# Strassen's seven block products for gate and up of three chunk pairs in a macaron transformer layer

## What was changed

Gate and up of the pairs 3, 4 and 5 are taken as a 2 x 2 block product: the blocks of the weights are two chunks by two halves of the model width, those of the tokens are the two halves of the width by two halves of the sequence. Seven block products of 256 tokens (products 1 to 7, for gate "g" and up "u") and block sums (Winograd's form of Strassen's algorithm) stand in for the eight of the plain product. VectorE makes the sums of the weight blocks (`sums`) from the raw panels, for a pair while the pair ahead of it is computed; the sums of the tokens are made once. They are split into high and low parts like all else. The sums of products are made partly by accumulation in PSUM, partly by copies of ScalarE and additions of VectorE. The order of the products among the down products, the order of the panel stream and the engines that make the low parts change with it. Since the Strassen pairs' weights lie in buffers of their own, the second FFN starts with pairs 6 and 1, whose gate and up weights are still there, and loads the down panel of pair 1 again in attention round 0; before it held 5 and 6.

```diff
...
+WINO = [3, 4, 5]
+WINO_CHUNKS = [2 * p + e for p in WINO for e in range(2)]
+PLAIN = [c for c in range(NC) if c not in WINO_CHUNKS]
+MIX = [("g", 1), ("u", 1), ("g", 6), ("u", 6), ("g", 7), ("u", 7), ("g", 5), ("u", 5), ("g", 2), ("u", 2),
+       ("g", 4), ("u", 4), ("g", 3), ("u", 3)]
+
+
 FFN1_START = [("gu", 0), ("gu", 1), ("gu", 2), ("d", 0)]
-FFN1_STEP = [([("gu", c + 3)] if c + 3 < NC else []) + ([("d", (c + 1) // 2)] if c % 2 and c < NC - 1 else [])
-             for c in range(NC)]
-for step, panel in zip(range(6, 13), [("k", 0), ("q", 0, 0), ("q", 0, 1), ("v", 0), ("o", 0, 0), ("o", 0, 1)]):
-    FFN1_STEP[step].append(panel)
+FFN1_STEP = {0: [("gu", 3)], 1: [("gu", 4), ("d", 1)], 2: [("gu", 5)], 3: [("gu", 6), ("d", 2)], 5: [("gu", 7)],
+             6: [("gu", 8), ("gu", 9), ("d", 3)], 8: [("gu", 10), ("gu", 11), ("d", 4)],
+             10: [("d", 5), ("gu", 12), ("gu", 13), ("k", 0), ("d", 6), ("q", 0, 0), ("q", 0, 1)],
+             12: [("v", 0), ("o", 0, 0)], 13: [("o", 0, 1)]}
...
+    if i == 0:
+        values = [("d2", 1)]
...
-PAIRS2 = [NPAIR - 2, NPAIR - 1] + list(range(NPAIR - 2))
-HELD2 = [(NPAIR - 2) % 2, (NPAIR - 1) % 2]
+PAIRS2 = [NPAIR - 1, 1, 0] + list(range(2, NPAIR - 1))
+HELD2 = [(NPAIR - 1) % 2, 1]
...
-LOW_ON_DVE = ({("gu", 1), ("d", 0)} | {("o", g, 1) for g in range(1, NG - 2)} |
+LOW_ON_DVE = ({("gu", 1), ("d", 0)} | {("gu", 2 * p + 1) for p in WINO} | {("d", 3), ("d", 4), ("d", 6), ("q", 0, 1)} | {("o", g, 1) for g in range(1, NG - 2)} |
               {("gu2", s, 1) for s in range(3, NPAIR)} | {("d2", s) for s in range(2, NPAIR)})
...
+
+            def whole(n, out):
+                tokens = slice(2 * P * n, 2 * P * (n + 1))
+                pool.wait_ge(n_hi_done, rows_to(2 * n + 1))
+                pool.wait_ge(n_lo_done, rows_to(2 * n + 1))
+                pool.tensor_tensor(out[:, :, :], f(n_hi[:, :, tokens]), f(n_lo[:, :, tokens]), ALU.add).then_inc(n_full, 1)
+
+            def s12_low(pair):
+                b = WINO.index(pair) % 2
+                pool.wait_ge(sums_high_done, made_before(pair, 2) + 1)
+                pool.tensor_tensor(s12_lo[b][:, :, :, :, :], s12[:, :, :, :, :], f(s12_hi[b][:, :, :, :, :]),
+                                   ALU.subtract).then_inc(s12_low_done, 1)
+
+            low(("gu", 2))
+            for c in range(NC):
+                for panel in FFN1_STEP.get(c, []):
+                    if panel == ("gu", 2 * WINO[1]):
+                        pool.wait_ge(t_low_done, 2)
                     low(panel)
+                if c < 2:
+                    whole(c, (n_early, n_late)[c])
+                elif c == 5:
+                    s12_low(WINO[0])
+                elif c // 2 + 1 in WINO[1:] and c % 2 == 0:
+                    s12_low(c // 2 + 1)
...
+
+            def sums_high(pair, which):
+                b = WINO.index(pair) % 2
+                if WINO.index(pair) >= 2:
+                    act.wait_ge(mixed_done, made_before(pair - 1, len(MIX)))
+                act.wait_ge(sums_done, made_before(pair, 4) + (2, 4)[which])
+                if which == 0:
+                    act.copy(s12_hi[b][:, :, :, :, :], s12[:, :, :, :, :]).then_inc(sums_high_done, 1)
+                else:
+                    act.copy(s4_hi[b][:, :, :, :], s4[:, :, :, :]).then_inc(sums_high_done, 1)
+
...
+            def mix_unit(pair, panels):
+                following = pair + 1 if pair + 1 in WINO else None
+
+                act.wait_ge(mixed_done, mixed(pair, "g", 1))
+                act.copy(mix_y("g"), mix_x("g")).then_inc(mix_copied, 1)
+                act.wait_ge(mixed_done, mixed(pair, "u", 1))
+                act.wait_ge(h_done, 2 * pair)
+                act.copy(mix_y("u"), mix_x("u")).then_inc(mix_copied, 1)
+                high(panels[0])
+                act.wait_ge(mixed_done, mixed(pair, "g", 6))
+                act.copy(silu_pair[:, 1, EARLY], mix_y("g")).then_inc(mix_copied, 1)
+                act.wait_ge(mixed_done, mixed(pair, "u", 6))
+                act.copy(up_late[:, EARLY], mix_y("u")).then_inc(mix_copied, 1)
+                act.wait_ge(mixed_done, mixed(pair, "g", 7))
+                act.copy(silu_pair[:, 1, LATE], mix_z("g")).then_inc(mix_copied, 1)
+                act.wait_ge(mixed_done, mixed(pair, "u", 7))
+                act.copy(up_late[:, LATE], mix_z("u")).then_inc(mix_copied, 1)
+                high(panels[1])
+                if following:
+                    sums_high(following, 0)
+                    if panels[2][0] == "gu":
+                        high(panels[2])
+                    sums_high(following, 1)
+                else:
+                    high(panels[2])
+                act.wait_ge(mixed_done, mixed(pair, "g", 4))
+                act.activation(silu_pair[:, 0, EARLY], mix_x("g"), ACT.Silu).then_inc(mix_silu_done, 1)
+                act.wait_ge(mixed_done, mixed(pair, "g", 3))
+                act.activation(silu_pair[:, 0, LATE], mix_y("g"), ACT.Silu).then_inc(mix_silu_done, 1)
+                act.wait_ge(mix_added, made_before(pair, 4) + 3)
+                act.activation(silu_pair[:, 1, :], silu_pair[:, 1, :], ACT.Silu).then_inc(mix_silu_done, 1)
+                for c in (2 * pair, 2 * pair + 1):
+                    act.wait_ge(h_done, c + 1)
+                    act.copy(h_hi[c % HELD][:, :], hf[c % 2][:, :]).then_inc(h_hi_done, 1)
+                for panel in panels[2 if following and panels[2][0] != "gu" else 3:]:
...
+            def sums(pair):
+                first, second = (raw[NUMBER["gu", 2 * pair + e] % RING][:, :].rearrange("p (m k n) -> p m k n", m=2, k=KT)
+                                 for e in range(2))
+                done = made_before(pair, 4)
+                dve.wait_ge(raw_in[NUMBER["gu", 2 * pair] % RING], 16 * (NUMBER["gu", 2 * pair] // RING + 1))
+                dve.wait_ge(raw_in[NUMBER["gu", 2 * pair + 1] % RING], 16 * (NUMBER["gu", 2 * pair + 1] // RING + 1))
+                if WINO.index(pair):
+                    dve.wait_ge(s12_low_done, WINO.index(pair))
+                dve.tensor_tensor(s12[:, 0, :, :, :], second[:, :, 0:2, :], second[:, :, 2:, :],
+                                  ALU.add).then_inc(sums_done, 1)
+                dve.wait_ge(sums_done, done + 1)
+                dve.tensor_tensor(s12[:, 1, :, :, :], s12[:, 0, :, :, :], first[:, :, 0:2, :],
+                                  ALU.subtract).then_inc(sums_done, 1)
+                dve.tensor_tensor(second[:, :, 0:2, :], first[:, :, 0:2, :], second[:, :, 0:2, :],
+                                  ALU.subtract).then_inc(sums_done, 1)
+                dve.wait_ge(sums_done, done + 2)
+                dve.tensor_tensor(s4[:, :, :, :], first[:, :, 2:, :], s12[:, 1, :, :, :],
+                                  ALU.subtract).then_inc(sums_done, 1)
+
+            def s4_low(pair):
+                b = WINO.index(pair) % 2
+                dve.wait_ge(sums_high_done, made_before(pair, 2) + 2)
+                dve.tensor_tensor(s4_lo[b][:, :, :, :], s4[:, :, :, :], f(s4_hi[b][:, :, :, :]),
+                                  ALU.subtract).then_inc(s4_low_done, 1)
...
+            def mix_tokens():
+                b11, b21 = n_early[:, 0:2, :], n_early[:, 2:, :]
+                b12, b22 = n_late[:, 0:2, :], n_late[:, 2:, :]
+                t1, t2, t3, t4 = (t_full[:, n, :, :] for n in range(4))
+                dve.wait_ge(n_full, 2)
+                dve.tensor_tensor(t1, b12, b11, ALU.subtract).then_inc(tokens_mixed, 1)
+                dve.wait_ge(tokens_mixed, 1)
+                dve.tensor_tensor(t2, b22, t1, ALU.subtract).then_inc(tokens_mixed, 1)
+                dve.tensor_tensor(t3, b22, b12, ALU.subtract).then_inc(tokens_mixed, 1)
+                dve.wait_ge(tokens_mixed, 2)
+                dve.tensor_tensor(t4, b21, t2, ALU.subtract).then_inc(tokens_mixed, 1)
...
+            def mix_unit(pair):
+                copies, silus, adds = made_before(pair, 6), made_before(pair, 3), made_before(pair, 4)
+                following = pair + 1 if pair + 1 in WINO else None
+                if following:
+                    sums(following)
+
+                dve.wait_ge(mix_copied, copies + 5)
+                dve.wait_ge(mixed_done, mixed(pair, "g", 5))
+                dve.tensor_tensor(silu_pair[:, 1, LATE], mix_y("g"), silu_pair[:, 1, LATE], ALU.add).then_inc(mix_added, 1)
+                dve.wait_ge(mix_copied, copies + 6)
+                dve.wait_ge(mixed_done, mixed(pair, "u", 5))
+                dve.tensor_tensor(up_late[:, LATE], mix_y("u"), up_late[:, LATE], ALU.add).then_inc(mix_added, 1)
+                if following:
+                    low(("gu", 2 * following + 1))
+
+                dve.wait_ge(mix_silu_done, silus + 1)
+                dve.wait_ge(mixed_done, mixed(pair, "g", 4))
+                dve.tensor_tensor(silu_pair[:, 1, EARLY], mix_z("g"), silu_pair[:, 1, EARLY], ALU.add).then_inc(mix_added, 1)
```

(236 more changed lines are left out.)

2 lines of the change are left out of this document (1 added, 1 removed).

## The computation

```python
def ffn(x, ln_w, gate_w, up_w, down_w):          # gate_w, up_w: 1792 x 512, down_w: 512 x 1792
    nx = x * rsqrt(mean(x**2, -1) + 1e-5) * ln_w
    g = nx @ gate_w.T
    u = nx @ up_w.T
    return (silu(g) * u) @ down_w.T

x = x + 0.5 * ffn(layernorm(x), ...)
x = x + attention(layernorm(x), w_qkv, w_o)      # 32 heads of 128, 8 key/value heads
x = x + 0.5 * ffn(layernorm(x), ...)             # the same weights as the first
```

## Baseline

| | before |
|---|---|
| median of 3 executions | 297.16 us (296.55 to 298.0) |
| profiled execution: span of the slowest core | 294.4 us (293.8 to 294.4 us over the 8 cores) |
| TensorE (PE) matmul busy | 289.8 us, 98% of the span, 1542 matmuls |
| TensorE weight load (PEld) busy | 249.1 us, 85% |
| VectorE (DVE) busy | 132.6 us, 45% |
| ScalarE (ACT) busy | 161.4 us, 55% |
| GpSimd (POOL) busy | 157.6 us, 54% |
| DMA | 41.68 MB, mean 142 GB/s |
| chain of work that ended last | PE 95%, DMA 2%, DVE 1% |

### Its profile

The page is one execution under the profiler, slowest core; times in us unless marked ns, Lnnn a source line. Parts: engine busy times, 40 slices in busy tenths (PEclk is TensorE's granted clock), DMA queues, the critical chain, the costliest instruction groups (busy, mean ns, idle before and its releaser), DMA issues.

```text
span 294.4 us, 4097 instructions; the slowest of 8 cores (293.8 to 294.4 us)
## 1 busy us (share of the span) xinstructions
PE 289.8 (98%) x1542; PEld 249.1 (85%) x1542; DVE 132.6 (45%) x286; ACT 161.4 (55%) x315; POOL 157.6 (54%) x88
## 2 busy tenths in 40 slices
PE   8899999999999999999999999999999999999996
PEld 8898888888888888879889898898989898878885
DVE  3874211111111113683453636374535548357673
ACT  2467242333535443245885777747865858686741
POOL 3536625266876852246395097725956183479400
PEclk9999999999999999999999999999999999999999
DMA  6955514243353643003154338470766346147911
GB/s 156 325 198 206 176 47 142 71 124 109 129 196 110 194 142 142 2 0 79 67 160 134 136 93 264 145 213 12 256 165 169 119 140 219 71 143 233 292 48 36
DMA packets 12115, 41.68 MB, mean 142 GB/s; under 512 B 1344, under 2 KB 1600, under 8 KB 12096
## 3 DMA queue, kind: packets, MB, share of 16 engines
q1 hardware_dynamic: 12096, 41.43, 44.6%
HBM read 41.16 MB, written 0.26 MB: 141 GB/s over the span
## 4 chain that ended last, share of the span: by engine, by line
PE 95%; DMA 2%; DVE 1%; ACT 0%; SPq 0%; issue 0%
PE bank L916 24%; PE bank L914 24%; PE bank L915 24%; PE bank L1083 3%; PE bank L1118 3%; PE bank L1123 2%; PE bank L1119 2%; DMA raw<-w_gu_dram 2%; PE bank L971 2%; PE bank L1098 1%; PE bank L1106 1%; PE bank L1042 1%; PE bank L1100 1%; PE bank L922 1%; PE bank L937 1%; PE bank L981 1%
## 5 line engine op out<-in xcount | busy, mean ns | idle before, releaser
L402 POOL TENSOR_TENSOR gu_lo<-raw,gu_hi 128x1024 fp32r<-128x1024 f32 x18 | 46.1, 2570 | 44.3 <-ACT gu_hi L480 44.3
L402 POOL TENSOR_TENSOR wq_lo<-raw,wq_hi 128x1024 fp32r<-128x1024 f32 x16 | 38.7, 2437 | 36.3 <-ACT wq_hi L480 29.6
L914 PE MATMUL bank<-n_hi,gu_hi 128*128 128x512 f32 (+1 forms) x104 | 39.6, 381 | 0.0
L915 PE MATMUL bank<-n_lo,gu_hi 128*128 128x512 f32 (+1 forms) x104 | 39.6, 381 | 0.0
L916 PE MATMUL bank<-n_hi,gu_lo 128*128 128x512 f32 (+1 forms) x104 | 39.6, 381 | 0.0
L704 DVE TENSOR_TENSOR hf<-bank,silu 128x512 f32<-128x512 f32 x14 | 9.7, 691 | 65.6 <-ACT silu L500 65.6
L500 ACT ACTIVATE silu<-bank 128x512 f32<-128x512 f32 x14 | 8.4, 597 | 47.7 <-PE bank L916 46.9
L914 PE MATMUL bank<-d_hi,h_hi 128*128 128x512 f32 (+1 forms) x72 | 28.2, 392 | 0.0
L916 PE MATMUL bank<-d_hi,h_lo 128*128 128x512 f32 (+1 forms) x72 | 27.7, 384 | 0.0
L915 PE MATMUL bank<-d_lo,h_hi 128*128 128x512 f32 (+1 forms) x72 | 27.6, 384 | 0.0
L480 ACT CAST gu_hi<-raw 128x1024 fp32r<-128x1024 f32 x22 | 22.8, 1052 | 4.1 <-DMA raw<-w_gu_dram 4.1
(11 more groups left out here) (179 smaller groups left out, 738.2 us busy)
## 6 DMA issues: line engine op xcount, KB each, us to landing
raw<-w_gu_dram SPq DMA_DIRECT2D x23, 512.0 KB, 4.4
raw<-w_q_dram SPq DMA_DIRECT2D x16, 512.0 KB, 4.3
raw<-w_o_dram SPq DMA_DIRECT2D x16, 512.0 KB, 4.5
raw<-w_d_dram SPq DMA_DIRECT2D x12, 512.0 KB, 5.7
raw<-w_k_dram SPq DMA_DIRECT2D x4, 512.0 KB, 4.3
raw<-w_v_dram SPq DMA_DIRECT2D x4, 512.0 KB, 3.6
x_others<-x_dram SPq DMA_DIRECT2D x3, 256.0 KB, 6.8
raw<-w_gu_dram SPq DMA_DIRECT2D x2, 256.0 KB, 6.5
```

The costliest lines, as they stand in the source:

```text
L402: pool.tensor_tensor(lo, raw[w % RING][:, :], f(hi), ALU.subtract).then_inc(low_pool_done, 1)
L914: pe.matmul(dst, w_hi, m_hi, start=first, stop=False)
L915: pe.matmul(dst, w_hi, m_lo, start=False, stop=False)
```

## Timing with the edit

New time over old: 0.9966, so close to no change.

| | before | after |
|---|---|---|
| median of 10 executions each | 296.72 us (296.33 to 298.0) | 295.94 us (295.5 to 332.36) |
| ratio to before, 95% interval | | 0.9966 [0.9954, 0.9977] |
| profiled execution: slowest core (all cores) | 294.4 us (293.8 to 294.4) | 294.2 us (293.1 to 294.2) |
| TensorE matmul busy | 289.8 us, x1542 | 287.7 us, x1650 |
| VectorE, ScalarE, GpSimd busy | 132.6, 161.4, 157.6 us | 173.4, 175.2, 157.1 us |

Two of the ten executions after (332.36 and 314.64 us) were disturbed; they are in the median and not in the ratio. By the ratio the kernel became faster by 0.34%, about 1.0 us, where 2.2 us had been forecast.

What follows compares the result with a forecast made beforehand. TensorE was taken to bound the changing stage; 2.6 us saved over three pairs less 0.4 us of new waits gave -2.2 us, so 295.0 us was predicted, range 293.8 to 297.4.

Steps and rivals of the forecast that it cites:

- TensorE bounds the stage: Stage that changes: TensorE busy in all of every window, 30 to 110 us, so its saved work comes off one for one.
- The saved time: Gate and up of three pairs: 10.9 us falls to 10.0 us per pair, about 0.85 us each, 2.6 us together.
- New waits: TensorE waiting for the added work on other engines in the changed stage: 0.4 us allowed.
- the forecast's range: Whole kernel time: 293.8 to 297.4 us, around a predicted 295.0 us.
- the likeliest outcome named: Whole kernel faster by over 0.5%, chance 0.68; within 0.5% had 0.22, slower 0.10.
- The places the forecast called tight: Pair 3's down weights, ready perhaps 1 us before use, and GpSimd's last splits, just ahead of the next normalisation.
- strongest way to a slower kernel: In-order ScalarE and VectorE queues hold TensorE at each pair and attention's normalisation: 5 us of waits, 299.6 us; slower: 0.10.
- 9 to 10 us of work per unit: Estimated work of ScalarE and VectorE each in a one-pair unit about 15.5 us long.
- half of GpSimd's time to spare: Before the change, 30 to 110 us: GpSimd had half its time or more free, except 70% busy in the last window.

## Review

### Why the forecast of the gain held in direction and failed in size

**TensorE bounds the stage, and its saved time comes off the end: right.** It was busy in all of every window from 30 to 110 us before. The stage is taken here from the first down product to the start of those kept for the end. With GpSimd's low parts put behind VectorE's block sums, which takes away the one new wait of TensorE, the stage fell from 87.04 to 84.74 us, 2.30 us, and the kernel to 0.9921 [0.9906, 0.9935] of its time, which is 2.3 us; nothing was given back in attention or the second FFN.

**The saved time, put at 2.6 us for the three pairs: a little too large.** A pair with its down products went from 16.32 to 15.55 us, 0.77 us less where 0.85 was forecast, so 2.3 us in all. The matmul of 256 columns was sized rightly at 0.120 us; 84 of them are 10.08 us, which the forecast rounded down to 10.0 while it took 10.9 for the 48 wide ones, that are 10.88. The block products save one multiplication in eight, but each half-width matmul costs 0.120 us against 0.227 / 2 = 0.1135 us, and this takes 84 x 0.0065 = 0.5 us of the 1.36 us per pair that columns alone would give.

**New waits, put at 0.4 us: the step that failed.** They were 1.5 us, all in one place: ahead of block product 6 of pair 3, the first of the three Strassen pairs, on all eight cores. With 0.1 us for the restart pair 3 took 17.16 us where an undisturbed pair takes 15.55 us. That turned 2.3 us into 0.7 us of the stage, and a forecast of 2.2 us into 0.34% (interval 0.23 to 0.46%), about 1.0 us. The 0.3 us between the two is not resolved by these runs, as the interval of the ratio spans 0.7 us. The time lay in the forecast's range, but the likeliest outcome named, faster by over 0.5%, did not come.

**Main cause of the small gain: VectorE's block sums beside GpSimd's splits, with the h of chunk 4 queued behind them.** Two of the four sums of pair 3's weights took 2.89 and 2.77 us instead of 0.68 us, because GpSimd was making low parts at that time; the h of chunk 4 came 4.3 us late; ScalarE stood idle for 6.5 us for it (2.2 us without the interference), and was about 1.5 us late with the PSUM copy that block product 6 waits for. With GpSimd's parts moved behind the sums, these took 0.68 us and the kernel 294.92 us, 0.9921 of the 297.34 us that the kernel before took beside it. With the h of chunk 4 moved ahead of the sums and GpSimd left alone, the kernel took 294.6 us, 0.991 [0.9896, 0.9925]. The first edit removed the wait and the second all but 0.1 us of it; so it takes both, the interference and the order, to lose the time. With only ScalarE's PSUM copies moved ahead of two of its splits it took 0.9949 [0.9933, 0.9966], and the stage 85.89 us against 86.35 us: two smaller waits came instead, 0.2 us for GpSimd's split of the sums and 0.5 us for VectorE's of the panel of chunk 7.

**The places the forecast called tight were not the ones.** It named the down weights of pair 3 and GpSimd's last splits ahead of the next normalisation; TensorE waited for neither. Its strongest way to a slower kernel was that PSUM copies behind splits in ScalarE's in-order queue, the splits waiting for loads, hold TensorE by over a microsecond at each pair. That came in kind, but once, at pair 3, and the queue was late for the h of chunk 4 and not for a load. The preparation of pairs 4 and 5 met the same interference and had the slack for it: one of pair 4's sums took 2.77 us, and while pair 5's sums found GpSimd idle (0.68 to 0.69 us each), the low part of one of its panels took 3.29 us instead of 1.2. The sums of these pairs lie at the start of a unit of 15.5 us, with no h behind them that is needed at once.

**Where the forecast went wrong in method.** It estimated 9 to 10 us of work per unit for ScalarE and VectorE each and set it against 15.5 us. For ScalarE that came near (11.3, 9.2 and 8.5 us in pairs 3, 4 and 5), but VectorE was busy for 14.9 us of the 17.16 us of pair 3, 11.1 us in pair 4 and 4.6 us in pair 5. It also saw half of GpSimd's time to spare in all but the last window, though GpSimd was busy for 17.00 of the 30 us from 50 to 80 us. And busy sums say nothing of instructions of two engines that hold each other up, nor of one late item at the head of an in-order queue. The only stretch where this mattered is not one of the steady units but the entry, where pair 3's preparation is squeezed between plain chunks. The Trainium skill, "SBUF — State Buffer", section "Who interferes with whom", states the rule: a VectorE instruction with two SBUF inputs contends with a GpSimd instruction that reads SBUF, and one with at most one SBUF input does not, outside the two-port modes. The traces agree on both: sums with two SBUF inputs took 0.68 us alone and 2.77 to 2.89 us beside GpSimd, the product with a PSUM input 0.69 us in the middle of a GpSimd split. The kernel before had a case of the first kind to warn of it, a low part of h that took 1.85 us instead of 0.69.

### What to carry to other kernels

When work is moved to VectorE, note for every instruction with both inputs in SBUF what GpSimd does at that moment, and price it at up to GpSimd's whole instruction (2.2 us on top of 0.68 us here, beside splits of 2.7 to 2.8 us); where it meets one, put what others wait for ahead of it. Check the first unit of a new software pipeline on its own, as its preparation lies in another neighbourhood than in the steady state. When a product is cut into narrower matmuls to save multiplications, price it by the measured distance of the narrow ones, not by columns.

### What the runs showed of the hardware

- VectorE sums of 512 float32 elements per partition, both inputs in SBUF: 0.68 us with GpSimd idle, 2.89 and 2.77 us beside GpSimd splits of 1,024 elements; each ended about 0.55 us after GpSimd's instruction did. A low part of 1,024 elements took 3.29 us instead of 1.2 and ended 1.1 us after GpSimd's instruction, so most of a VectorE instruction's own time came after GpSimd's end in both sizes. GpSimd's second split took 2.84 us against 2.40 us when undisturbed, so that the cost fell mostly on VectorE. A sum that began 0.3 us ahead of a GpSimd split kept its 0.68 us, and the split took 2.63 us. The Trainium skill, "VectorE: DVE Perf Modes", section "The TRN2 errata — SBUF-src ops pay a fixed extra latency per instruction", has (N+151)/0.96 ns for an fp32 tensor_tensor, which is 691 ns at N = 512; the undisturbed 0.68 to 0.69 us agree.
- At the full clock, matmuls of 512 columns lie 0.227 us apart and those of 256 columns 0.120 us. The difference of 256 columns is 0.107 us, which leaves about 13 ns per matmul beside its columns (0.120 - 0.107), an estimate from these two widths, in a stream where each matmul has its own weight load.
- 84 matmuls of 256 columns with waits between groups of six ran without a gap in pairs 4 and 5 (15.55 us measured, 84 x 0.120 + 24 x 0.227 = 15.53 us): accumulation into halves of a bank, with ScalarE and VectorE reading finished products from PSUM meanwhile, cost TensorE nothing that shows.
